# Attention over a masked graph: the high planes for the DMA transpose cast on ScalarE, and the final sum and the next rows' stages moved by one step

**Profiler page.** The page is one execution under the profiler, slowest core; times in us unless marked ns, Lnnn a source line. Parts: engine busy times, 40 slices in busy tenths (PEclk is TensorE's granted clock), DMA queues, the critical chain, the costliest instruction groups (busy, mean ns, idle before and its releaser), DMA issues. The chain is left out here.

```text
span 964.2 us, 19245 instructions
## 1 busy us (share of the span) xinstructions
PE 919.1 (95%) x6507; PEld 662.0 (69%) x6507; DVE 839.6 (87%) x1523; ACT 541.0 (56%) x968; POOL 743.1 (77%) x1374
## 2 busy tenths in 40 slices
PE   5869999999999999999999999999999999999997
PEld 3326777777777777777777777777777777777776
DVE  4899989889988988998898999889988989998873
ACT  4455555555555555555655555655556655556564
POOL 1139879779788788797797887887977978878776
PEclk9989999999999999999999999999999999999999
DMA  9469999999999999999999999999999999999946
GB/s 321 175 215 222 271 248 253 273 245 267 268 253 237 266 264 266 263 238 275 233 261 264 274 235 265 265 247 255 265 281 232 260 269 246 238 269 256 193 93 121
DMA packets 328753, 237.25 MB, mean 246 GB/s; under 512 B 306256, under 2 KB 315600, under 8 KB 316368
## 3 DMA queue, kind: packets, MB, share of 16 engines
q1 hardware_dynamic: 328656, 236.04, 98.2%
HBM read 157.35 MB, written 3.15 MB: 166 GB/s over the span
## 5 line engine op out<-in xcount | busy, mean ns | idle before, releaser
L369 POOL TENSOR_TENSOR planes<-probs,planes 128x256 f16<-128x256 f32 x576 | 406.8, 727 | 0.0
L698 DVE CUSTOM_DVE_ANT_0 probs<-ps_scores,adj_in,s_unscale 128x1024 f32<-128x1024 f32 x288 | 368.2, 1279 | 18.5 <-issue 0.9
L365 POOL CAST planes<-probs 128x256 f16<-128x256 f32 x576 | 256.1, 474 | 155.4 <-issue 142.0
L540 ACT CAST pt_hi<-ps_pt 128x512 f16<-128x512 f32 x288 | 168.1, 584 | 365.4 <-PE ps_pt L439 364.0
L548 ACT ACTIVATE probs<-probs,exp_bias 128x1024 f32<-128x1024 f32 x288 | 331.9, 1152 | 22.4 <-DVE exp_bias L712 22.3
L718 DVE TENSOR_TENSOR pt_lo<-ps_pt,pt_hi 128x512 f16<-128x512 f32 x288 | 197.0, 684 | 76.2 <-ACT pt_hi L540 75.7
L681 DVE TENSOR_SCALAR adj_in<-adj_in 128x1024 f32<-128x1024 int32 x288 | 242.6, 842 | 0.0
L423 PE MATMUL ps_scores<-ut_hi,h_hi 128*128 128x512 f16 x576 | 219.5, 381 | 17.1 <-DVE unit_max L698 12.2
L425 PE MATMUL ps_scores<-ut_hi,h_lo 128*128 128x512 f16 x576 | 219.5, 381 | 0.0
L424 PE MATMUL ps_scores<-ut_lo,h_hi 128*128 128x512 f16 x576 | 219.3, 381 | 0.0
L439 PEld LDWEIGHTS ps_pt<-ident,probs 128*128 128x128 f32 x1152 | 143.4, 141 | 53.2
(11 more groups left out here) (67 smaller groups left out, 670.2 us busy)
## 6 DMA issues: line engine op xcount, KB each, us to landing
adj_in<-adj SPq DMA_DIRECT2D x96, 1536.0 KB, 7.3
planes_t<-planes SPq DMA_TRANSPOSE x288, 6.5
x_in<-x SPq DMA_DIRECT2D x6, 512.0 KB, 4.0
probs<-v SPq DMA_DIRECT2D x6, 512.0 KB, 7.3
y<-out_sb SPq DMA_DIRECT2D x24, 128.0 KB, 3.0
w_sb<-w SPq DMA_DIRECT2D x1, 64.0 KB, 3.8
```

Source lines behind the costliest of these rows:

```text
L365: nc.gpsimd.tensor_copy(planes[:, s, 0, :, b, :], p).then_inc(plane_hi_done, 1)
L369: last = nc.gpsimd.tensor_tensor(planes[:, s, 1, :, b, :], p, planes[:, s, 0, :, b, :], ALU.subtract)
L698: nc.vector.tensor_tensor_reduce(out=probs[:, slot[j, b, u], :], in0=ps_scores[:, n % 2, :], in1=adj_in[:, n // ADJ_UNITS % ADJ_RING, n % ...
```

**Timings so far.**

| | before |
|---|---|
| median of 3 runs | 963.51 us (959.12 to 964.23) |
| the profiled execution: its own time / its span | 966.11 us / 964.2 us |
| TensorE matmul / weight load busy | 919.1 us (95%) / 662.0 us (69%) |
| VectorE busy | 839.6 us (87%) |
| GpSimd busy | 743.1 us (77%) |
| ScalarE busy | 541.0 us (56%) |
| granted TensorE clock, mean | 0.994 |

**Task.**

```python
def _L0_gnn_ref(xx_anchor, input, adj, weight):      # all 6144 rows, D = 128
    anchor_adj = jnp.einsum('md,de,ne->mn', xx_anchor, weight, input)
    scores = jnp.where(adj > 0, anchor_adj, NEG_PAD)   # adj: int32, 6144 x 6144
    atten = jax.nn.softmax(scores / TEMPERATURE, axis=1)
    return atten @ input
h = jnp.maximum(_layernorm(x, axis=-1), 0.0)
x = x + _L0_gnn_ref(h, L0_gnn_input, adj, L0_gnn_weight)
```

**Modification.** The cast of the high plane of a DMA tile leaves GpSimd and becomes a ScalarE instruction; GpSimd keeps the remainder (input minus high plane). The stages were at steps STEPS + 1 and STEPS + 2 for a = 2 and 3; they are now at STEPS + 1 and STEPS + 3 on both engines. The DMA transposes stay at STEPS + 3 and STEPS + 4. FINISH, the final sum, goes from TURN_OUT + 2 to TURN_OUT + 1 (step 16 to 15 of a pair), Q_TURN and Q_SCALE, the next rows' transpose and scaling, from 17 and 18 to 18 and 19.

```diff
-    SPLIT = STEPS - 1
-    SEND = SPLIT + 2
+    SPLIT_HI = {2: STEPS + 1, 3: STEPS + 3}
+    SPLIT_LO = {2: STEPS + 1, 3: STEPS + 3}
+    SEND = STEPS + 1
...
-    FINISH = TURN_OUT + 2
-    Q_TURN = 17
-    Q_SCALE = 18
+    FINISH = TURN_OUT + 1
+    Q_TURN = 18
+    Q_SCALE = 19
...
-            def split_planes(j, u, a):
-                d, n = dma_tile[j, u, a], UNITS * j + u
+            def plane_lo(j, u, a):
+                d = dma_tile[j, u, a]
                 s = d % PLANE_RING
-                pool.wait_ge(exp_done[0], n + 1)
-                pool.wait_ge(exp_done[1], n + 1)
-                if d >= PLANE_RING:
-                    pool.wait_ge(planes_turned[s], 16 * (d // PLANE_RING))
-                for b in range(2):
-                    p = probs[:, slot[j, b, u], a * TILE:(a + 1) * TILE].rearrange("p (c k) -> p c k", c=CH_TILE)
-                    nc.gpsimd.tensor_copy(planes[:, s, 0, :, b, :], p).then_inc(plane_hi_done, 1)
                 for b in range(2):
                     p = probs[:, slot[j, b, u], a * TILE:(a + 1) * TILE].rearrange("p (c k) -> p c k", c=CH_TILE)
                     pool.wait_ge(plane_hi_done, 2 * d + b + 1)
...
-                    for jj, u in at(G, SPLIT + a, PER_UNIT, UNITS):
+                    for jj, u in at(G, SPLIT_LO.get(a, END), PER_UNIT, UNITS):
                         if crosses(u, a):
-                            split_planes(jj, u, a)
+                            plane_lo(jj, u, a)
...
+            def plane_hi(j, u, a):
+                d, n = dma_tile[j, u, a], UNITS * j + u
+                s = d % PLANE_RING
+                act.wait_ge(exp_done[0], n + 1)
+                act.wait_ge(exp_done[1], n + 1)
+                if d >= PLANE_RING:
+                    act.wait_ge(planes_turned[s], 16 * (d // PLANE_RING))
+                for b in range(2):
+                    p = probs[:, slot[j, b, u], a * TILE:(a + 1) * TILE].rearrange("p (c k) -> p c k", c=CH_TILE)
+                    nc.scalar.copy(planes[:, s, 0, :, b, :], p).then_inc(plane_hi_done, 1)
...
+                for a in range(PER_UNIT):
+                    for jj, u in at(G, SPLIT_HI.get(a, END), PER_UNIT, UNITS):
+                        if crosses(u, a):
+                            plane_hi(jj, u, a)
```

**Outcome.** New time over old: 0.984, so faster.

The kernel with the change takes 947.69 us (median of 4 runs, 947.57 to 948.77) beside 963.87 us before (median of 4): a ratio of 0.984, 95% interval 0.981 to 0.988. The profiled execution after the change took 947.57 us and spans 945.7 us, granted clock 0.996; the profiled one before took 966.11 us, 2.2 us more than its kernel's median, so traces compared with each other give a larger gain than medians do.

What follows compares the result with a forecast made beforehand. The prediction took TensorE to set the pace, busy 373.44 of 380 us. From 963.5 us it took off 16 for the removed wait and added 1 for the end, giving 948 us, range 942 to 956 us.

Steps and rivals of the forecast that it cites:

- the moved steps take the whole wait away: Next rows' transpose waiting for the final sum: sums a step earlier, transpose a step later, wait entirely gone, 13.8 to 19.0 us.
- shorter masks on VectorE are off the path: VectorE's masks: less work on GpSimd may shorten them, but off the path; no time was counted for it.
- The forecast for ScalarE: ScalarE: 576 added casts at 378 ns, 218 us in all, fit its idle time before the casts at L540 without delay.
- The slower outcome that was priced at 977 us: ScalarE delays the casts at L540, TensorE waits about 0.2 us in each of 144 units: 29 us; slower had chance 0.07.
- The gain was put at 16 us: TensorE's wait for the final sum, over 21 pairs of row blocks: removal worth 13.8 to 19.0 us, taken as 16.
- 1 us was allowed for the end: End of the program: ScalarE replaces GpSimd in the chain with more work per unit; 1 us lost, 3 at most.

**Why the time was right and one step behind it was not.**

**The main cause.** Once per pair of row blocks, TensorE's transpose of the next rows waited for VectorE's final sum; its weight loads sat idle 19.0 us over 21 such waits. With the change no such wait is left, TensorE is busy all of the 380 us between 120 and 500 us (373.44 before), and from the first scores to the last it takes 18.5 us less. The end of the program grew by 0.9 us. In medians this is 947.69 us beside 963.87 us, a ratio of 0.984 (0.981 to 0.988).

**The forecast that the moved steps take the whole wait away: right.** With only the final sum and the transpose moved, both planes still on GpSimd, the kernel took 948.0 us. Even one of the two moves was enough: the sum a step earlier 948.2 us, the transpose a step later 947.4 us.

**The step that failed: that shorter masks on VectorE are off the path.** The prediction said that GpSimd's lost casts might shorten the masks and left that out of the sum. But two masks stand in VectorE's queue straight ahead of the final sum, and that sum is what TensorE waited for. With only the planes moved to ScalarE and both steps left where they were, the kernel took 949.7 us and the wait was gone. The two masks before the sum shown took 1.24 and 1.08 us before the change and 0.69 us each with the planes alone: 0.94 us less, against 0.9 us for which the weight load had stood idle. So the change holds three cures for one wait (shorter masks, an earlier sum, a later transpose), each sufficient, and since the wait can be removed only once, they do not add up in the time. They differ in the slack that they leave, the time from the end of the sum to the transpose's weight load, in the stretches read: 0.12 us before, while it waited; 0.15 us with the planes alone, which is hardly any room; 0.53 us with the transpose alone a step later, 0.81 us with the sum alone a step earlier, 2.10 us with both steps, and 2.66 us with the full change.

**How GpSimd lengthens a mask.** In the kernel before, a mask and GpSimd's work take turns. This is GpSimd beside the masks that started at 538.45 and 541.02 us:

```profile
537.84 1.30 POOL L369 TENSOR_TENSOR planes<-probs,planes 128x256 f16<-128x256 f32 x2
539.08 1.20 POOL L365 CAST planes<-probs 128x256 f16<-128x256 f32 x2
540.25 1.31 POOL L369 TENSOR_TENSOR planes<-probs,planes 128x256 f16<-128x256 f32 x2
```

The remainders end at 539.14 and 541.56 us; the masks end at 539.69 and 542.10 us, 0.55 and 0.54 us after them, whatever their own start was. It is so throughout: each of the 115 masks of that kernel that took over 0.85 us ended 0.54 or 0.55 us after a GpSimd instruction's end, and with the planes alone only 24 such masks are left. In the other direction, two casts that begin while a mask runs take 1.20 us in place of 0.73, and in the kernel after the change two remainders that begin 0.28 us into a mask take 1.57 us in place of 1.30, while that mask keeps its 0.69. The Trainium skill, page "SBUF — State Buffer", section "Who interferes with whom", says that tensor_scalar in a two-port mode and a GpSimd instruction exclude each other, and that the one which issues first holds the ports for the whole instruction while the other blocks; the trace agrees on the times in both directions, with the numbers just given; that the mask runs in such a mode is not shown by any run here. The masks' mean went from 842 to 751 ns with the change. That this is the link was tested: with the planes on ScalarE and GpSimd given its old casts again for a tile that nobody reads, the wait came back in all 21 places, at 8.7 us in place of 19.0, and the kernel took 957.8 us (0.996 of the kernel before measured beside it) where without them it took 949.7 us (0.984); of its longer span 8.0 us lie before the last scores and 2.2 us behind them. Only about half of the wait came back because the masks before the sum were 0.75 and 1.05 us there, not 1.24 and 1.08: 0.42 us more than two at 0.69, and 0.41 us of idle time in each place. GpSimd's instructions fell at other moments. Why they fell so was not settled. Moving GpSimd's planes of one tile a step later, with no work taken away, left 15.4 us of the 19.0 us and changed nothing that can be measured in the time (ratio 0.999, 0.998 to 1.001).

**The forecast for ScalarE: that the casts fit was right, their size was put too high.** The new casts took 404 ns each, for which 378 ns had been taken from a cast of the same size; but pairs of them overlap (two take about 0.7 us), and some of their time overlaps other ScalarE work, so ScalarE's busy time went from 541.0 to 712.9 us, 171.9 us more and not 218. GpSimd's fell from 743.1 to 517.2 us, 225.9 us and not 256. The casts went into the idle time ahead of ScalarE's casts out of PSUM (pt_hi), which fell from 334.3 to 171.0 us between 100 and 900 us. VectorE's wait for those casts went from 59.7 to 66.6 us there, and TensorE did not wait for them. The slower outcome that was priced at 977 us needed ScalarE to hold up TensorE in every unit; that did not occur.

**Size.** The gain was put at 16 us, a value picked between 13.8 and 19.0, and 1 us was allowed for the end; that sum is 948.5 us and was given as 948. The medians fell by 16.2 us, but the traced executions by 18.5 us, near the upper bound: of the kernel before, a slower one was traced (966.11 us, where the four timed ones lie between 959.12 and 965.27). So that the time came within 0.3 us of the forecast is partly luck. In the traces, from one transpose to the next it was 37.80 us and is 36.94 us, at a granted clock of 1.00 in both. These 0.86 us are nearer to the 0.90 us of idle time before the weight load than to the 0.66 us before the matmul, so the former tells better what a stalled TensorE lost here. The 1 us for the end was 0.9 us, and the planes bring it: from the last scores to the end it is 37.2 us with the full change and with the planes alone, and 36.2 to 36.3 us in the kernel before and in all four others that have both planes on GpSimd. By which instructions the end grew was not read. That the first scores come 0.9 us earlier was not forecast, and no run here shows why.

**What to carry to other kernels.**

When a short wait recurs, measure how long the consumer stands idle each time (here 0.9 us) and list everything that stands in the producer's queue ahead of what is waited for; whatever shortens that queue by so much is a full cure, and the second and third cure bring only slack. Look at the slack too: here the shorter masks alone left hardly any. "Off the critical path" must be checked against the queue in front of the instruction that ends the wait, not against the engine's share of busy time. Where VectorE has masks or casts between SBUF tiles, look at what GpSimd does in the same microsecond before moving work to or from it.

**What was not expected of the hardware.**

- A mask of 128x1024 (int32 to f32, SBUF to SBUF) that meets a GpSimd remainder takes up to 1.24 us in place of 0.69, and ends 0.54 or 0.55 us after a GpSimd instruction, in all 115 masks over 0.85 us of the kernel before. The custom maximum operation with one input in PSUM stayed at a mean of 1279 or 1280 ns in every kernel, whatever GpSimd did.
- ScalarE's 576 casts from SBUF ran beside both without any sign of it: 387 to 432 ns each, and with the planes alone on ScalarE 263 of the 288 masks took 0.70 us or less. No run has the casts without VectorE and GpSimd at work.
